# One decoder layer with routed experts on one core: the first expert tiles placed among the last routing batches, with a second plan

### Which function is being tuned?

```python
x = _layernorm(x + attn(x, W_qkv, W_out))                    # 16 heads, 128 queries x 64 keys a segment
x = _layernorm(x + xattn(x, ctx, Wq, bq, ..., Wo, bo))       # 16 heads, 77 keys
logits = x @ router_w
e = argmax(logits); weight = softmax(logits)[e]
x = _layernorm(x + weight * (gelu(x @ w1[e] + b1[e]) @ w2[e] + b2[e]))
```

### What does the change do?

The expert part is planned twice. After batch 11 the counts are summed and a first plan is made: of the tiles that 12 batches fill, only whole ones are taken, and of these the first NEARLY = 12 x 2 - 13 = 11. After batch 15 a second plan makes the other 34. The number of tiles stays 45. The tile buffers that must not lie over live routing buffers become their own; xg, b2r, yo, w1b and hT lie over buffers of the routing that are dead once the last self-attention is done, with waits for that in place of `tail_of_part1`. The tiles' steps become entries of the same tables: some stand in the drain tables, the rest are generated by five short tables (PE_TILES and so on). The filler matmuls, `settled` in the tile loop and the separate loops go. All tables are new, also for the ramp and the repeated part, and HELD with them. The loads of the weights become entries of SP's table, and each use waits for its own.

```diff
+    EARLY = 12
+    NEARLY = EARLY * TPB - (E - 1)
+    PLANNED = (EARLY - 1, B - 1)
...
         PE_LAST = """
-            x1T0:14 probT50:13 probT51:13 qx0:14 attend5:13 probT00:15 x2T0:12 scores2:14 probT01:15 ox1:13
...
+            attend4:15 attend5:15 hid:1 ox1:15 rows:2 rows:3 y:0 hid:2 rk0:13 x2T0:15 y:1 rt0:15 rk0:14 rows:4
+            hid:3 tot0:1 y:2 rk0:15 spr0:1
...
         DVE_ORDER = """
-            mean20@3 reciprocal0@1 less_max1@1 r_first0@5 r_onehot0@5 sum1@1 reciprocal1@1 r_gate_sum0@5 max2@2
...
+            sum2@2 r_onehot0@5 sum3@2 max4@2 reciprocal2@2 reciprocal3@2 r_max0@4 less_max4@2 oa0@1 oa1@1
...
+            scale5:14 rstd21:13 r_count_tile0:12 gather:0 scale2:15 scale3:15 rstd20:14 x1r0:15 r_less_max0:13
...
+            place_v3:14 load_e0:13 place_v4:14 place_v0:15 place_v1:15 place_v2:15 slots:0 place_v3:15
+            place_v4:15 bias_row:0 store_x0:13 slots:1 store_x1:13 slots:2 slots:3 bias_row:1 bias_row:2
...
+        PE_TILES = "hid@0 rows@-1 y@1"
+        ACT_TILES = "gelu@1 wa@0 rows@0"
+        DVE_TILES = "wd@-1 agg@4 eps@4 bias@3 res@3 stat@3 norm@4"
+        POOL_TILES = "gather@-4 pow@2 put@3"
+        SP_TILES = "bias_row@0 slots@-2"
...
+            for j in range(-SLOTS_AHEAD, NTILE + 5):
+                for entry in tiles.split():
+                    what, lag = entry.split("@")
+                    b = j - int(lag)
+                    if 0 <= b < NTILE and (what, b) not in done:
+                        yield what, "", b
...
+        def w1_copy(eng, copy, c, name, j):
+
+            wait_plan(eng, j)
+            if j == 0:
+                eng.wait_ge(experts_loaded.sem, 32 * E)
+
+                wait(eng, sc_done["a"], B - 1)
+                wait(eng, kblk_made, B - 1)
+                wait(eng, pv_done["a"], B - 1)
+                wait(eng, taken["oa"], B - 1)
+            e = expert_of(eng, j)
+            wait(eng, f["h_done"], j - 2, held="w1_copy.1", part=c)
+            copy(w1b[:, j % 2, c, :], w1s[:, bass.ds(e, 1), c, :].rearrange("p a f -> p (a f)")).then_inc(
                 f[name].sem, 1)
...
+        def pe_hidden(pe, j):
+
+            if j < 2:
+                wait(pe, sub_done["x"], B - 1)
+            wait(pe, f["gelu_done"], j - 2, held="pe_hidden.1")
+            pe.wait_ge(f["w1_copied_act"].sem, f["w1_copied_act"].at(j))
+            pe.wait_ge(f["w1_copied_dve"].sem, f["w1_copied_dve"].at(j))
+            pe.wait_ge(f["xgT_copied"].sem, f["xgT_copied"].at(j))
...
+        def act_rows(act, j):
+            wait(act, f["h_done"], j - 2, held="act_rows.1")
+            act.wait_ge(f["xgT_done"].sem, f["xgT_done"].at(j))
+            nc.scalar.copy(xgT[:, j % 2, :], bank_of("rows", "", j)[:, 0:D]).then_inc(f["xgT_copied"].sem, 1)
+
+        def act_gelu(act, j):
+            wait_plan(act, j)
...
+            e = expert_of(act, j)
+            wait(act, f["y_done"], j - 2, held="act_gelu.1")
+            act.wait_ge(f["h_done"].sem, f["h_done"].at(j))
...
+        def pool_gather(pool, j):
+            if j == 0:
+                pool.wait_ge(rows_cleared.sem, 1)
+            if j in (0, NEARLY):
+                for t in range(TPB):
+                    wait(pool, x2_stored[t], PLANNED[phase_of(j)])
+            wait(pool, f["res_done"], j - XR, held="pool_gather.1")
+            wait_ring(pool, slots_loaded, j, held="pool_gather.2")
```

More of the change, by code:

```diff
@@ L417, in named, with in_order @@
             return name, what[len(name):]
-        def in_order(first, table, last):
+        def in_order(first, table, last, tiles):
             for entry in first.split():
@@ L536, in sp_routing @@
                             vx_placed[b % 2].sem, 16)
+                elif what == "slots":
+                    sp_slots(sp, b)
+                elif what == "bias_row":
+                    sp_bias_row(sp, b)
                 else:
@@ L579, in load_experts, with sp_slots @@
             sp.dma_start(d2, s2.rearrange("(c p) d -> p c d", p=P)).then_inc(experts_loaded.sem, 16)
+        def sp_slots(sp, j):
+            wait_plan(sp, j)
+            if j in (0, NEARLY):
+                for n in range(2):
+                    for t in range(TPB):
+                        wait(sp, entered[n][t], PLANNED[phase_of(j)] // 2)
+            row = sp.value_load(plan_i[0:1, phase_of(j), 0, j:j + 1], min_val=0, max_val=LIST_ROWS - P)
+            wait_ring(sp, slots_loaded, j - XR, held="sp_slots.1")
+            with nc.allow_non_contiguous_dma("a token's number and weight"):
+                sp.dma_start(slots[:, j], lists[bass.ds(row, P), :]).then_inc(slots_loaded[j % XR].sem, 16)
@@ L605, in _ @@
-            sp.dma_start(flat_lists[:, half:], fill[:, 0:2 * (LIST_ROWS // P) - half]).then_inc(lists_filled.sem, 16)
-            sp_routing(sp)
-            sp.wait_ge(plan_ready.sem, 1)
-            tail_of_part1(sp)
-            for sig in (*entered[0], *entered[1]):
-                sp.wait_ge(sig.sem, sig.at(B // 2 - 1))
-            def slots_load(j, g, m):
-                row = sp.value_load(row_i[0:1, j:j + 1], min_val=0, max_val=LIST_ROWS - P)
-                wait_ring(sp, slots_loaded, g, m, XR)
-                with nc.allow_non_contiguous_dma("a token's number and weight"):
-                    sp.dma_start(slots[:, j], lists[bass.ds(row, P), :]).then_inc(slots_loaded[m].sem, 16)
@@ L874, in _ @@
-            for _ in range(5):
-                nc.tensor.matmul(ps_s[:, 2, :], ident[:], w1s[:, 0, 0, :], start=True, stop=True)
-            gathered_rows(0, 0, 0)
-            for_tiles(pe, one, 1)
         def act_probT(act, part, b):
@@ L1068, in dve_take @@
             s = sums(which, k)
+            wait(dve, ln_done[which], b - 1, k, held="dve_take.4", part=job + part)
             if job == "oa":
```

865 lines of the change are left out of this document (477 added, 388 removed).

### What did one profiled run look like?

One profiled execution on the slowest core, in us unless ns is written; L12 is line 12 of the kernel. 1 busy time (PEld: TensorE's weight loads), 2 busy tenths in 40 slices (PEclk: granted clock), 3 DMA queues, 4 the chain that ended last, 5 costly groups with the idle time before them and its releaser, 6 DMA issues.

```text
span 662.5 us, 16738 instructions
## 1 busy us (share of the span) xinstructions
PE 600.9 (91%) x5750; PEld 489.5 (74%) x5750; DVE 478.4 (72%) x1122; ACT 343.1 (52%) x864; POOL 410.1 (62%) x565
## 2 busy tenths in 40 slices
PE   6879999999999999999999998773699999999990
PEld 4657777777777777777777776553399999999990
DVE  3378888998998988988988989653046565665652
ACT  2345665666565665665656656330244545455540
POOL 3344755766767767767766766544437777777752
PEclk9779999999999999999999999975899999999996
DMA  8011134134134133133232231200223333333200
GB/s 254 25 21 34 45 89 127 35 100 126 19 117 127 19 116 99 47 114 86 61 114 65 74 99 34 65 17 8 63 73 96 96 95 89 87 103 96 62 25 0
DMA packets 76419, 50.10 MB, mean 76 GB/s; under 512 B 38950, under 2 KB 70698, under 8 KB 76336
## 3 DMA queue, kind: packets, MB, share of 16 engines
q1 hardware_dynamic: 70992, 40.60, 22.6%
q0 software_dynamic: 5344, 8.44, 4.2%
HBM read 40.54 MB, written 10.60 MB: 77 GB/s over the span
## 4 chain that ended last, share of the span: by engine, by line
PE 51%; POOL 23%; issue 12%; DVE 10%; DMA 1%; ACT 1%; SPq 1%; POOLq 0%
PE ps_r L716 19%; PE ps_r L637 11%; POOL out L1446 7%; POOL xg L1434 6%; PE ps_s L659 5%; POOL prob L1297 4%; DVE mx L1030 4%; POOL rs L1454 4%; PE ps_s L650 3%; DVE den L1049 3%; PE ps_r L704 3%; PE ps_r L692 3%; PE ps_r L752 2%; PE ps_r L770 2%; DVE prob L1041 1%
## 5 line engine op out<-in xcount | busy, mean ns | idle before, releaser
L1297 POOL TENSOR_TENSOR prob<-prob,rden 128x616 f32<-128x616 f32 (+1 forms) x96 | 139.5, 1453 | 100.1 <-DVE rden L1061 98.8
L891 ACT COPY probT<-ps_r 128x512 f32<-128x512 f32 x192 | 89.2, 486 | 83.1 <-PE ps_r L637 83.1
L1030 DVE TENSOR_REDUCE mx<-ps_s 128x8 f32<-128x616 f32 (+1 forms) x96 | 89.5, 932 | 30.0 <-PE ps_s L650 17.2
L911 ACT ACTIVATE prob<-prob 128x616 f32<-128x616 f32 (+1 forms) x96 | 79.8, 831 | 54.0 <-DVE prob L1041 54.0
L637 PE MATMUL ps_r<-ident,prob 128*128 128x128 f32 (+1 forms) x576 | 92.3, 290 | 12.8 <-POOL prob L1297 12.8
L1049 DVE TENSOR_REDUCE den<-prob 128x8 f32<-128x616 f32 (+1 forms) x96 | 89.1, 929 | 18.7 <-ACT prob L911 18.7
L1005 ACT ACTIVATE hT<-ps_s,b1t 128x128 f32<-128x128 f32 x180 | 51.6, 368 | 81.3 <-PE ps_s L856 81.3
L856 PEld LDWEIGHTS ps_s<-xgT,w1b 128*128 128x128 f32 x720 | 88.4, 194 | 6.4 <-ACT xgT L995 4.1
L856 PE MATMUL ps_s<-xgT,w1b 128*128 128x128 f32 x720 | 89.6, 278 | 3.1 <-ACT xgT L995 3.1
L1041 DVE TENSOR_TENSOR prob<-ps_s,mx 128x616 f32<-128x616 f32 (+1 forms) x96 | 88.7, 924 | 1.2
L637 PEld LDWEIGHTS ps_r<-ident,prob 128*128 128x128 f32 (+1 forms) x576 | 65.3, 146 | 30.7 <-POOL prob L1297 15.7
(11 more groups left out here) (142 smaller groups left out, 1076.8 us busy)
## 6 DMA issues: line engine op xcount, KB each, us to landing
w1s<-in_w SPq DMA_DIRECT2D x14, 512.0 KB
w2s<-in_w SPq DMA_DIRECT2D x14, 512.0 KB
b2r<-in_b SPq DMA_DIRECT2D x45, 128.0 KB, 3.2
xT<-in_x_cols SPq DMA_DIRECT2D x16, 256.0 KB, 3.0
xres<-in_x SPq DMA_DIRECT2D x16, 256.0 KB, 3.1
x_rows<-x2s SPq DMA_DIRECT2D x32, 128.0 KB, 1.7
xkT<-in_xk_cols SPq DMA_DIRECT2D x16, 128.0 KB, 2.2
ctxT<-in_ctx_cols SPq DMA_DIRECT2D x16, 77.0 KB, 2.1
```

Source lines behind the costliest of these rows:

```text
L891: nc.scalar.copy(probT[0:rows, par, first:last], src[0:rows, 0:last - first]).then_inc(pT_copied[kind].sem, 1)
L1030: nc.vector.tensor_reduce(m, s, axis=AX, op=ALU.max).then_inc(max_done[kind].sem, 1)
L1297: nc.gpsimd.tensor_tensor(p, p, rden[:, par, 0:heads, None].to_broadcast([P, heads, width]), ALU.mult).then_inc(scaled[kind].sem, 1)
```

### How long did it take before?

| | us |
|---|---|
| median of 3 runs | 665.21 |
| lowest, highest | 663.78, 668.43 |
| profiled execution | 664.19 |
| its span, from the first to the last instruction | 662.5 |

### What was predicted before the run?

TensorE was taken as the bound in the repeated table and expert tiles, not in about 70 us around the drain and some 14 us of ramp. Terms summed to -22.5 us from 664.2, giving 642 us, range 622 to 659.

### What happened to the run time?

Run time went down by 5.0%.

The changed kernel takes 631.68 us (median of 10 runs, 629.28 to 634.93) beside 664.62 us before (10 runs): ratio 0.950, interval 0.9478 to 0.9522. The forecast was 642, the range 622 to 659. The profiled execution has a span of 630.3 us, 32.2 less than the 662.5 of before, where the forecast's terms make 22.5.

A forecast was written before the change was run, and what follows sets the result against it.

The forecast's parts named there:

- Terms 1 and 2: Stretch behind the routing, 16.8 us saved, and the first expert tiles, 12.9 us saved by moving into the drain.
- term 2: First tiles: hidden layers 1 to 4 now lie in the drain, 12.9 us saved.
- the 3 us of wait: Between last rank matmul and hidden layer 4: wait for the second plan's chain (3.7 us before), partly covered by tile 2's y.
- rival 4: Mixing does less: second plan not covered, POOL's batch 15 entry behind two gathers; 10 us come back, 652 us; chance 0.06.
- Term 3: Routing drain with tile work and four more ACT table loads: 66 us in place of 68.8, 2.8 us saved.
- rival 2: Drain grows through waits on SP, POOL and table loads: 2.8 us saved becomes 12 lost, 657 us; chance 0.13.
- Term 4: Running tiles: ACT's weights copy ahead of the tokens copy delays each hidden layer 0.33 to 0.34 us; 13.6 us lost.
- Rival 1: Running tiles: ACT's new order costs nothing, hidden by slack and queueing; 628 us; chance 0.15.
- Term 5: Repeated table: later scores of the sixth unit lose 2.4 us; bounds 5.9 saved to 10 lost.
- The walk through DVE's order: Repeated table: sixth unit's scores some 0.6 us late, 0.4 replacing earlier stalls; 0.2 us lost a batch over 12 batches.
- Rival 3: Repeated table loops through DVE: scores wait 3 us, period 28.2, 31 us lost, 671 us; chance 0.07.
- Term 6: Ramp: batch 0's norm and first transposes of x come 5 to 6 us earlier; 6 us saved.

The follow-up runs named there:

- e6: e1 with DVE making the second plan ahead of the last gates' sum and ACT copying tile 4's tokens and weights earlier: 615.42 us, ratio 0.9233.
- e7: e1 with the edits of e5 and e6 together: 610.57 us, ratio 0.9187.
- e5: e1 with SP storing the second half of batch 14's rows directly behind the first half: 612.20 us, ratio 0.9182.
- e1: The changed kernel with ACT's old order in the running tiles (Gelu, next tokens, then weights): 613.24 us, ratio 0.9235.
- e2: The kernel before with ACT's new order in the tile loop, weights copied ahead of tokens: 684.07 us against 665.88, ratio 1.028.
- e9: The changed kernel, tables untouched, with the 30 additional waits of e4 written out: 641.21 us, ratio 0.9609.
- e10: e7 with POOL gathering tile 7 ahead of the entries of batches 14 and 15: 607.52 us, ratio 0.912.
- e4: The changed kernel with the old ramp and repeated tables of PE, ACT, DVE and POOL, 30 more waits written out: 665.97 us, ratio 0.9997.

### Why was the prediction right and where it failed?

**Terms 1 and 2** came as forecast (term 2 by the cut of the table, which counts these layers at the step of before), but the reason given for the 3 us of wait was wrong. Not the plan's chain set it: the spread waited for ACT's copy of the tokens of tile 4, behind three table loads, and DVE's plan itself stood behind the sum of the last gates, which waited for the Exp between those loads. DVE's timeline of the changed kernel:

```profile
426.83 0.41 DVE L1180 TENSOR_SCALAR x2s<-sum2b,mv,rstd 128x256 f32<-128x256 f32 x1 [1.78 <-DMA x_rows<-x2s]
...
435.68 0.18 DVE L1216 TENSOR_REDUCE lsum<-lexp 128x2 f32<-128x28 f32 x1 [2.74 <-ACT lexp L1038]
...
437.65 0.21 DVE L1308 TENSOR_SCALAR plan_f<-start_f,tile_at 128x1 f32<-128x1 f32 x1
```

e6 and e7 took both away, and 0.3 us was left. The tiles do cover the second plan: from hidden layer 4 on the waits of PE hold no gather and no plan, so rival 4 falls here; its mechanism, POOL's queue, came back in e5 to e7 once the drain was shorter.

**Term 3** has the right size, in part by luck: with the same drain tables e1 took 2.2 us longer to the last rank matmul. The four table loads more are there, at 1.28 us each. Around the one between Gelu and Exp stands 0.02 on either side: the Gelus end at 434.10, the load starts at 434.12 and ends at 435.40, and Exp starts at 435.42. The Trainium skill ("ScalarE: Activation LUTs", What ACT_TABLE_LOAD costs) puts a switch at about 2.66 us with its drain; here a switch measured 1.32, and the measurement decides. Its advice to batch the calls of one set bears on this place, as the last three loads stood ahead of the copy that the second spread waited for; no run batched them. Of rival 2 a wait of its kind is real, the first row above: the norm waited 1.78 us for a store that SP had behind token lists; it was too small to turn the term.

**Term 4** had the right mechanism, as e1 and e2 show from both sides, and too small a size: 0.49 us a step, not 0.33 to 0.34. The forecast took the times of a PE that runs on: 2.08 us from a hidden layer to its Gelu, then 1.93 to the end of the copy of the tokens, then 0.05 to the next layer. Where PE stands still ahead of the layer, the first is 2.15 and the last 0.14, which makes 4.22; in e2 they are 2.19 and 0.05, with 1.92 between, which makes 4.16. Of the 21.4 us the order makes 18.9, as e1 shows; the rest stands in e1 too, most of it in the first step, 5.43 us in both. Rival 1 had a number near the result (628) and is false: the order costs these 18.9 us. The register load cost nothing that shows: ACT's copy of the weights starts 0.12 ahead of the Gelus' end. The 0.6 us that the Trainium skill ("DMA: Bandwidth & Descriptors", Latency and other measured facts) gives for it does not come on top.

**Term 5** failed, in sign and in its bound. The step was "PE has 5.9 us of idle time in the stretch, so the gain is at most 5.9": the table gave 9.8, and 11.8 by the period (12 x 0.98), of which the one stop took back 1.9. It read TensorE's busy time as work. The part of a wait that lies under the modelled end of the matmul before is not shown as idle, as the 0.17 of 0.29 us above; the three rows by batch have the size. The Trainium skill ("Perfetto Trace Analysis", Tensor Engine Instruction (MATMUL, LD_WEIGHTS)) says that TensorE's end is estimated, not observed; the trace agrees, as 24.59 us do what 25.09 busy us did. The walk through DVE's order, +0.2 a batch, found a wait that did not come and none of those that went: the subtraction of the fifth unit ends at 264.12, and PE starts the scores of the sixth at 264.75, 0.95 us behind the start of the four matmuls ahead of them, the distance that such a group has elsewhere without a wait (0.95 to 0.98). Rival 3 falls with it.

**Term 6** was right in its place (the first transposes of x came 5.2 us earlier, forecast 5 to 6) and short by 4.2 us. The rest lies behind it and in the clock. Windows of the ramp, before and after:

```profile
24.00:40.00 16.00, 14.01 (x122) 10.77 (x120) 9.61 (x15) 5.64 (x13) 4.67 (x9) 0.96 0.07 20
40.00:52.00 12.00, 10.21 (x90) 7.48 (x91) 7.80 (x14) 6.87 (x13) 5.88 (x6) 0.72 0.19 45
```

```profile
24.00:40.00 16.00, 14.76 (x164) 11.43 (x166) 12.25 (x20) 9.44 (x21) 7.32 (x9) 1.00 0.23 61
40.00:52.00 12.00, 11.33 (x143) 8.86 (x139) 10.62 (x22) 7.45 (x19) 8.23 (x12) 1.00 0.40 121
```

From 40 to 52 us PE's granted clock was 0.72 before, a mean of both levels, with waits of 1.48 and 0.67 us in that stretch; it is 1.00 now, with no wait over 0.55. 10.21 busy us at 0.72 are, as an estimate, some 2.9 us more than at full speed. Part of the ramp's gain varies from run to run: its end lies at 75.35 to 78.84 us (by the scores that stand at 76.48 in the changed kernel) in the eight profiles of this ramp, e9's among them.

So the errors of terms 4 (7.8 us too good) and 5 and 6 (12.2 and 4.2 too bad) went against each other, and the time fell inside the range for reasons that the sum had only in part.

### What carries over to other kernels?

When idle time of an engine is used as a bound on what a new order can gain, ask first whether its ends are modelled: here the distance of the same group from start to start, in two places, tells more than its busy share. When work moves to where an engine used to wait, check what the handover costs from a standstill, and which queue, here ACT's, POOL's and SP's, holds the next needed item behind others. A shorter stretch shows its worth only when the next queue is served too: of the 4.7 us by which e7 led e1 at hidden layer 4, 2.8 went back at POOL until a gather was moved.

### What was not expected of the hardware?

From a standstill PE's hidden layer let its Gelus start 0.07 to 0.11 us later than in a dense run; why the handover ahead of it takes 0.14 us in the changed kernel and 0.05 in e2 stays open. In three of the thirteen traces PE stood still in the table for 1.66 to 2.55 us with no releaser in the trace, once in the changed kernel and in e10, twice in e9, and the batch took 1.9 to 4.7 us more each time. e9 has 30 waits more than the changed kernel, but e4, with the same 30, has no such stop; the cause stays open. After the 2.19 us wait ahead of the second spread, hidden layer 4 took 3.09 us in place of 2.02: the granted clock was 0.62 from 439.42 to 442.30, for most of it the lower level.
